# The last graph's expert products moved ahead of the other graphs' aggregations and supports

### What does this kernel compute?

```python
# dense expert layer: 8 experts, every token through all of them, weighted by a gate
ex_out = jnp.einsum('td,edf->etf', layernorm(x), W_exp) + b_exp[:, None, :]
x = x + jnp.einsum('etf,te->tf', ex_out, weights)
# graph layer: three times a product with the weights and one with the adjacency
def _gcn_layer(x, adj, W, b):
    support = jnp.einsum('bnf,fh->bnh', x, W)
    return jnp.einsum('bnm,bmh->bnh', adj, support) + b
h = relu(_gcn_layer(layernorm(x), adj, W1, b1))
h = relu(_gcn_layer(h, adj, W2, b2))
x = x + _gcn_layer(h, adj, W3, b3)
```

### Which lines change?

The step of graph 63 is written out on the four compute engines in another order. TensorE does all of that graph's remaining expert products first, with only `support(1)` of graph 61 (THIRD) between them; both aggregations and both supports that stood among the products, and `aggregate(1)` of graph 62, follow behind them. VectorE takes `norm_b` of graph 62 and one `finish` after the second bank of experts, and `low_agg` of graph 62 after `stats_b` of graph 63. GpSimd takes the reciprocal root of graph 63 ahead of the two `split_agg`. ScalarE follows TensorE's new order. The tail that comes after, from `support(1, PENULT)` on, keeps its order on TensorE. No operation is added or left out.

```diff
--- before.py
+++ after.py
@@ -296,6 +296,7 @@
         mT_hi, mT_lo = mT[:, 0:KD * SLOTS], mT[:, KD * SLOTS:2 * KD * SLOTS]
 
         PENULT, LAST = Graph(B - 2, B // 2 - 1, 0), Graph(B - 1, B // 2 - 1, 1)
+        THIRD = Graph(B - 3, B // 2 - 2, 1)
         CHUNKS = 2 * HW // D
         HIGH_FROM, LOW_FROM = 12, 14
         ZERO_FROM = 12
@@ -781,7 +782,10 @@
                 pair_and_sum(half)
             pairs_of_graphs(pool, step, COMBINE + 2 * TT, B - 2)
             step(Graph(B - 2, B // 2 - 1, 0), nx2=False)
-            step(Graph(B - 1, B // 2 - 1, 1), nx2=False)
+            add_b3(PENULT)
+            norm_rstd(pool, LNB, "d", B - 1)
+            split_agg(2, THIRD)
+            split_agg(1, PENULT)
             add_b3(LAST)
             split_agg(2, PENULT)
 
@@ -1051,7 +1055,13 @@
             step(Graph(BEFORE + 1, BEFORE // 2, 1))
             pairs_of_graphs(act, step, BEFORE + 2, B - 2)
             step(Graph(B - 2, B // 2 - 1, 0), nx2=False)
-            step(Graph(B - 1, B // 2 - 1, 1), nxt=False, nx2=False)
+            keep_gwT(LAST)
+            keep_bias(LAST)
+            relu(1, THIRD)
+            hi_agg(0, PENULT, keep=False)
+            hi_agg(2, THIRD)
+            relu(0, PENULT)
+            hi_agg(1, PENULT)
             relu(1, PENULT)
             hi_agg(0, LAST, keep=False)
             hi_agg(2, PENULT)
@@ -1618,9 +1628,17 @@
                 pair_and_sum(half)
             pairs_of_graphs(dve, step, COMBINE + 2 * TT, B - 2)
             step(Graph(B - 2, B // 2 - 1, 0), nx2=False)
-            step(Graph(B - 1, B // 2 - 1, 1), nxt=False, nx2=False)
+            combine(LAST, 0)
+            combine(LAST, 1, between=lambda: low_gw(LAST))
+            norm_b(PENULT)
+            finish(Graph(B - 4, B // 2 - 2, 0))
+            combine(LAST, 2)
+            combine(LAST, 3)
+            merge(LAST)
+            stats_b(LAST)
+            low_agg(PENULT)
             norm_b(LAST)
-            finish(Graph(B - 3, B // 2 - 2, 1))
+            finish(THIRD)
             low_agg(LAST)
             low_last(1)
             finish(PENULT)
@@ -1928,7 +1946,21 @@
             step(Graph(BEFORE + 1, BEFORE // 2, 1))
             pairs_of_graphs(pe, step, BEFORE + 2, B - 2)
             step(Graph(B - 2, B // 2 - 1, 0))
-            step(Graph(B - 1, B // 2 - 1, 1), nxt=False)
+            turn_gw(LAST)
+            experts(LAST, 0, 1)
+            for c in (1, 2):
+                experts(LAST, c, 0)
+                if c == 2:
+                    bias(LAST)
+                experts(LAST, c, 1)
+            support(1, THIRD)
+            experts(LAST, 3, 0)
+            experts(LAST, 3, 1)
+            aggregate(0, PENULT)
+            aggregate(2, THIRD)
+            support(0, PENULT)
+            support(2, THIRD)
+            aggregate(1, PENULT)
             support(1, PENULT)
             aggregate(0, LAST)
             support(0, LAST)
```

### What did one profiled run look like?

How to read it: one execution, slowest core, us unless ns; L and a number is a source line. 1 busy time by engine, 2 the same in 40 slices (tenths; PEclk the granted TensorE clock), 3 DMA queues, 4 the chain that set the end, 5 groups by cost and what they waited for, 6 DMA issues and landing times.

```text
span 1110.0 us, 27266 instructions
## 1 busy us (share of the span) xinstructions
PE 1075.4 (97%) x6943; PEld 952.3 (86%) x6943; DVE 876.7 (79%) x2588; ACT 556.6 (50%) x1573; POOL 619.6 (56%) x951
## 2 busy tenths in 40 slices
PE   6899998999999989999999999999999999999997
PEld 5667776888888879999999998888888888888886
DVE  4897777888888865887777866888888888888883
ACT  4666663434434456787777763434333343433332
POOL 3564332566666555776767653556556555565432
PEclk9999999999999999999999999999999999999997
DMA  6767764122212316767777731222222222221100
GB/s 172 221 204 227 228 203 143 49 70 78 73 61 73 107 59 213 239 217 246 226 244 236 230 112 44 62 63 78 69 66 73 69 70 70 69 82 63 50 22 22
DMA packets 134536, 136.04 MB, mean 123 GB/s; under 512 B 16492, under 2 KB 120392, under 8 KB 134472
## 3 DMA queue, kind: packets, MB, share of 16 engines
q1 hardware_dynamic: 129752, 126.10, 36.0%
q0 software_dynamic: 3072, 8.39, 2.2%
q10 hardware_dynamic: 1648, 0.80, 0.3%
HBM read 97.10 MB, written 38.14 MB: 122 GB/s over the span
## 4 chain that ended last, share of the span: by engine, by line
PE 70%; DVE 11%; POOL 6%; issue 6%; DMA 3%; ACT 2%; SPq 1%; POOLq 0%; DVEq 0%; ACTq 0%
PE bank L88 18%; PE bank L90 18%; PE bank L89 18%; PE bank L1785 8%; DVE msplit L1531 3%; POOL rstd L361 3%; PE bank L1800 2%; DMA wraw<-in_L_ffn_w_dram 2%; DVE stats L348 2%; PE bank L1730 1%; PE bank L1741 1%; DVE msplit L1538 1%; POOL veps L358 1%; DVE mxn L368 1%; DVE xn L368 1%
## 5 line engine op out<-in xcount | busy, mean ns | idle before, releaser
L88 PE MATMUL bank<-wsplit,xT_lo 128*128 128x512 f32 x512 | 208.6, 407 | 0.9 <-ACT my L1007 0.9
L89 PE MATMUL bank<-wsplit,xT_hi 128*128 128x512 f32 x512 | 203.1, 397 | 0.0
L90 PE MATMUL bank<-wsplit,xT_hi 128*128 128x512 f32 x512 | 202.8, 396 | 0.0
L1428 DVE SCALAR_TENSOR_TENSOR even<-bank,gw,even 128x256 f32<-128x256 f32 x320 | 153.1, 478 | 29.5 <-PE bank L90 27.2
L659 POOL TENSOR_TENSOR aT_lo<-aT,aT_hi 128x256 fp32r<-128x256 f32 x126 | 94.1, 747 | 137.7 <-ACT aT L914 136.6
L742 POOL TENSOR_TENSOR h_lo<-hf,h_hi 128x512 fp32r<-128x512 f32 (+1 forms) x92 | 140.3, 1549 | 21.7 <-ACT hf L1001 21.4
L909 ACT CAST aT_hi<-bank 128x256 fp32r<-128x256 f32 x190 | 71.2, 375 | 128.5 <-PE bank L1785 126.4
L90 PEld LDWEIGHTS bank<-wsplit,xT_hi 128*128 128x128 f32 x512 | 96.5, 189 | 23.1
L88 PE MATMUL bank<-mT,msplit 128*128 128x256 f32 (+1 forms) x368 | 103.9, 282 | 6.0 <-issue 3.5
L88 PE MATMUL bank<-gnn_hi,aT_lo 128*128 128x256 f32 x384 | 108.8, 283 | 0.9 <-DVE aT_lo L1369 0.9
L90 PE MATMUL bank<-gnn_hi,aT_hi 128*128 128x256 f32 x384 | 108.6, 283 | 0.0
(11 more groups left out here) (218 smaller groups left out, 3219.9 us busy)
## 6 DMA issues: line engine op xcount, KB each, us to landing
wraw<-in_L_ffn_w_dram SPq DMA_DIRECT2D x92, 512.0 KB, 4.7
kept<-st SPq DMA_DIRECT2D x64, 192.0 KB, 1.9
xa<-in_x_dram SPq DMA_DIRECT2D x64, 128.0 KB, 2.1
vin<-kept SPq DMA_DIRECT2D x64, 128.0 KB, 2.1
xin<-in_x_dram SPq DMA_DIRECT2D x64, 128.0 KB, 2.3
out_dram<-xo SPq DMA_DIRECT2D x64, 128.0 KB
routed_x<-zeros SPq DMA_DIRECT2D x22, 256.0 KB, 2.2
adjin<-in_adj_dram SPq DMA_DIRECT2D x64, 64.0 KB, 2.0
```

The source lines that it names most:

```text
L88: pe.matmul(out, lhs_lo, rhs_hi, start=first, stop=False)
L89: pe.matmul(out, lhs_hi, rhs_lo, start=False, stop=False)
L90: return pe.matmul(out, lhs_hi, rhs_hi, start=False, stop=last)
L1428: nc.vector.scalar_tensor_tensor(out=dst[:, :], in0=bank[EXPERT_BANK[c]][:, h * D:(h + 1) * D], scalar=gw[g.par][:, e:e + 1], in1=start[:, ...
```

### What were the times without the change?

| | |
|---|---|
| median of 3 runs | 1111.37 us (1109.79 to 1114.09) |
| profiled execution | 1111.77 us, span 1110.0 us |
| TensorE busy | 1075.4 us (97%) |
| VectorE busy | 876.7 us (79%) |
| GpSimd busy | 619.6 us (56%) |
| ScalarE busy | 556.6 us (50%) |
| chain that ended last | TensorE 70%, VectorE 11%, GpSimd 6%, issue 6%, DMA 3%, ScalarE 2% |

### What was predicted before the run?

Behind the last expert product a chain of waits sets the end. The last graph's first aggregation starts near 1096.9, 2.4 us later, and the same 13.4 us follow: 1113.4 us expected, range 1110.4 to 1116.0.

### Faster or slower?

The edit hardly moved the run time (+0.32%).

The changed kernel took 1114.05 us (median of 12 runs, 1110.67 to 1119.28) where the kernel before took 1110.72 (12 runs, 1109.69 to 1114.09). The ratio is 1.0032, interval [1.0019, 1.0044]: slower by about a third of a per cent, 3.3 us by the medians.

The account below looks back on a forecast made before the run.

Parts of the forecast that it names:

- The products end about 1.2 us earlier: TensorE, graph 63's step: two aggregations and one support, about 1.7 us, leave the products, which end near 1089.0.
- The wait for the gate's low part: TensorE ahead of the bias product: a new wait of some 0.45 us, set against the 1.7 us leaving the products.
- The norm gains a little more: Graph 63's norm, with no GpSimd split ahead of the reciprocal root: applied near 1092.4 instead of 1093.97, without reaching the path.
- The late splits move the last graph's aggregation by 2.4 us: Graph 62's low_agg moves from 1087.35 to about 1091.3; graph 63's first aggregation, behind support(1) of 62, starts near 1096.9.
- The clock may fall earlier and rise earlier too: TensorE's granted clock in the tail: idle time comes earlier, so the clock may fall earlier and also rise earlier.
- the same 13.4 us: From the last graph's first aggregation to the end of the last sum: 13.4 us, unchanged, mostly at a clock averaging 0.67.
- the tail would be some 3 us shorter at the upper clock: Tail behind the products: some 3 us shorter if TensorE's clock stayed at its upper level.
- The way to clearly slower: Clock falls before graph 62's supports and stays low to the end: some 3 us more, about 1117 us; slower 0.06.

### Why was the prediction right, and which step was off?

**The outcome and its main cause.** The forecast was 1113.4 us in 1110.4 to 1116.0 and no change beyond half a per cent; 1114.05 was measured, ratio 1.0032. The main cause is order. Along with the bunched products, the change put the low split of graph 62 behind graph 63's norm statistics on VectorE, and the split of graph 61 behind graph 63's reciprocal root on GpSimd. TensorE's queue still holds graph 63's first aggregation behind a support of graph 62 that needs the chain from those splits. So the aggregation started 16.25 us after the step began and not 11.88. With matmuls that nothing reads put into TensorE's waits, so that its clock stayed up in both kernels, the changed one was still 2.38 us behind (1111.47 against 1109.09), and its aggregation started 2.58 us later. With only the two splits put back, and the clock up without fillers, it started at 12.91 us: the places of the splits are 1.55 of the 2.58 us, and 1.03 stay with the rest of the change, the products that now stand ahead of all of graph 62's aggregations above all. That kernel took 1110.14 us, ratio 1.0003 to the kernel before, at a higher granted clock (0.9945 against 0.9918 in the mean over all runs).

That the time came within 0.7 us of the forecast is partly luck. The forecast adds 2.0 us to the 1111.37 us known then; measured were 3.3 us, on a kernel before that took 1110.72 us over more runs. The prediction's steps also add up to a little more than it says: an aggregation of graph 62 at 1093.8, 2.15 and 1.1 us make 1097.05 and not 1096.9, and 2.4 us on 1111.37 make 1113.8; for the 0.4 us less it gives no working.

**The products end about 1.2 us earlier: right.** 1.27 us in the trace. The wait for the gate's low part ahead of the bias product was put at 0.45 us and took 0.20. Two aggregations and one support left the products, as the prediction says; the second support, of graph 61, stood behind the last product before, too.

**The norm gains a little more, but the gain does not reach the path: right.** The norm was applied 1.51 us earlier, for a forecast of 1.57, and its result then waited 6.35 us for TensorE's queue. When the aggregation alone was let ahead of graph 62's support, it started at 12.80 us even with the splits left late, 1.66 us ahead of the changed kernel at the same clock (14.46).

**The late splits move the last graph's aggregation by 2.4 us: right at the upper clock, short at the clock that came.** The forecast had `support(0)` of graph 62 at 9.3 us from the step's start and `support(2)` of graph 61 at 10.5; they came at 9.12 and 10.55. From there the sum used durations at the upper level and came to 14.3 for the aggregation. In the changed kernel with its waits filled it started at 14.46, 2.58 us later than in the filled kernel before. In the plain changed kernel the clock fell just ahead of the support of graph 61, so that it, the aggregation behind it and graph 62's next support ran at the lower level, a group of four aggregation matmuls in 1.05 us where 0.61 had been: the last graph's aggregation came at 16.25.

**"The clock may fall earlier and rise earlier too": half wrong.** This is the step that was off: the sum goes by the upper level ahead of the aggregation and by the same 13.4 us behind it, and has nothing for a longer stretch at the lower clock. The clock fell 1.3 us earlier by the step's count (10.40 against 11.73) but rose 5.5 us later (27.47 against 21.97), so that it was low for 17.1 us in place of 10.2. The last sum came 4.68 us later in the profiled pair and 2.47 in the filled pair, so about 2.2 us there go with the clock, 1.8 of them ahead of the aggregation (16.25 against 14.46). In the times it is less, about 1 us: 3.33 us between the plain medians, 2.38 between the filled ones. That last 1 us is a remainder of medians taken in different sets of runs and was not measured by itself.

**The forecast that the tail would be some 3 us shorter at the upper clock: right for an execution, too much for the average.** The kernel before ended its last sum 2.97 us earlier with the waits filled (22.34 against 25.31), but its ratio was only 0.9987, about 1.4 us. Why the runs gained half of what the trace shows is not known; their mean granted clock goes from 0.988 to 0.997 without the fillers, 0.990 in the profiled execution, so it was hardly low for equally long in each of them.

**The way to clearly slower, 1117 us with the clock low from ahead of graph 62's supports to the end, was no idle thought.** In the profiled execution (1114.83 us) the clock fell ahead of the second of these supports and rose again 2.5 us ahead of the end of the last sum. The slowest run of the changed kernel took 1119.28 us, at the lowest mean granted clock of the twelve (0.985). It is the tail of the spread, not its middle.

### What carries over to other kernels?

When work is bunched on the busiest engine, read what the other in-order queues then do first: here the products ended 1.27 us earlier and the norm came 1.51 us earlier, while two splits for the graphs before went behind that graph's norm statistics and reciprocal root, and the last graph's work went behind those splits. An earlier result is worth nothing if its consumer's queue holds something that got later. And two holds in series must be moved together: either one alone brought at most 0.5 us at the support that waits for both, together they brought 1.5. When the clock can differ between two kernels, compare them at one clock too: with both splits back the run times looked as if nothing was lost, and 1.03 us at the aggregation still were.

### What did the runs show of the hardware that was not expected?

TensorE's clock was not the same from one execution to the next with the same waits. In the kernel that lets only graph 63's aggregation ahead of graph 62's support, TensorE does the same work as in the changed kernel up to 11.4 us from the step's start, with waits of 1.67 and 0.33 us. There the clock stayed at 2.4 GHz to the end of TensorE's work; in the changed kernel it fell in the second of these waits (0.34 us) to 1.2 GHz, for 17.1 us. What decides between the two is not shown. With GpSimd's split of graph 61 alone put back ahead of the reciprocal root, TensorE idled 1.67 us and then 1.54 and its clock stayed up too; the last sum ended at 24.20 us, against 29.99 in the changed kernel, of which the order explains about 0.6 us (24.81 in the changed kernel with its waits filled). The run times spread accordingly: the changed kernel's 12 runs span 8.6 us at mean granted clocks of 0.985 to 0.994, and its 10 runs with the waits filled 3.3 us at 0.994 to 0.997.

Matmuls that nobody reads, put into these waits, shortened the kernel before from 1110.53 to 1109.09 us (ratio 0.9987 [0.9976, 0.9998]). Sized to the waits, they did not delay the last graph's first aggregation in its trace: it started at 11.88 us with them and without.
